# PE's order within an expert step: turn of h ahead of gate/up, down of the step before behind it

## The chip, the core and the metric

The kernel runs on one core of a Trainium2 chip. The metric is the device time of one execution in microseconds (us); of several runs the median counts. The engines are PE (TensorE, matmul), PEld (its weight loads), DVE (VectorE), ACT (ScalarE), POOL (GpSimd) and SP (SyncE, which here only issues DMAs). Each has its own queue of instructions, and they meet at semaphores.

## The reference, cut to what matters

Four phases follow each other: a latent attention, an expert layer, a rotary attention, and the same expert layer again. The change lies in the expert layer, which for 1024 tokens computes:

```
shared = silu(gu[:, :I_sh]) * gu[:, I_sh:] @ se_down_w.T      # all tokens
probs = softmax(x @ gate_w.T); weights, sel = top_k(probs, 4)
for each of 60 experts:                                      # I = 176, H = 256
    gu_e = x @ w13_e.T
    h = silu(gu_e[:, :I]) * gu_e[:, I:]
    acc += cw_e[:, None] * (h @ w2_e.T)
```

## The kernel before

All arithmetic is float32. The chosen token-expert pairs are sorted by expert and padded to slots of 32 rows (SLOT). One step works on 4 slots at once (LANES = 4), each in its own group of 32 rows of the 128, each with the weights of its own expert; there are 47 steps (STEPS) in either expert phase. The whole of the steps is written out as straight code for each engine, one helper per piece, called in a loop over k that Python unrolls. The order of those calls is the order of the engine's queue.

What one step k consists of:

- GpSimd gathers 128 rows of x with an indirect DMA (`gather`, L958) four steps ahead, and scatters the result rows (`scatter`, L1305).
- PE turns x with two transposes (`turn_x`, L1329, signals x_turned). VectorE copies the turned x from PSUM (`copy_x`, L1464, xgT_done).
- Lane 0 reads its expert's weights straight from a ring of 16 entries (RING) that SyncE fills by DMA (L948, L949; `confirm_expert`, L954, raises w_ready). Lanes 1 to 3 can't share an instruction with lane 0, so their weights are copied to lane buffers of depth 3: VectorE copies lanes 1 and 2 (`near_up`, L1473, of w13; `near_down`, L1482, of w2), ScalarE lane 3 (`far_up`, L1409; `far_down`, L1417). Which ring entry a lane needs is a number in the SBUF tile `row`; `value_load` reads it into a register (TENSOR_LOAD; L1395 in `lane_entry`, L1335 in PE's `gate_up`).
- PE multiplies gate and up (`gate_up`, L1342 for lane 0 and L1347 for the others, signals gu_done).
- ScalarE takes SiLU of the gate half (`silu`, L1425, silu_done), VectorE multiplies it with the up half and the routing weight (`gate`, L1490, h_done).
- PE turns h (`turn_h`, L1358, h_turned), ScalarE copies it from PSUM (`copy_h`, L1431, hT_done), PE multiplies down (`down`, L1370 and L1375, down_done), ScalarE copies y (`copy_y`, L1439, y_done).

PSUM banks, h, turned x and turned h are double buffered. SyncE loads the next expert into a ring entry when down_done shows that its last reader is through.

PE's order in pass k of the loop is turn_x(k+1), gate_up(k), turn_h(k-1), down(k-2). ScalarE's is silu(k), copy_h(k-1), far_down(k), copy_y(k-2), far_up(k+2). VectorE's is copy_x(k+1), near_up(k+1), gate(k), near_down(k).

A semaphore wait can stand in an instruction itself, as with the first transpose of `turn_h`, or in an instruction of the queue ahead of it (EVENT_SEMAPHORE, or a register operation) where there are more waits than one.

Of the kernel before, what the change touches and what calls it, by code (L numbers as in the profile page):

```python
# [889 lines left out]
def experts(nc, g, a, tag, before, run, out):  # L890

    with ExitStack() as ctx:
# [374 lines left out]
        with ExitStack() as inner:  # L1267
# [18 lines left out]
            with nc.Block() as block:  # L1286
# [11 lines left out]
                @block.gpsimd  # L1298
                def _(pool):
                    pool.memset(h[:, :, :], 0.0).then_inc(h_cleared, 1)  # L1300

                    def scatter(k):

                        pool.wait_ge(y_done, before_this + k + 1)
                        pool.indirect_dma_start(g["y_dram"], bass.IndirectOffsetOnAxis(ap=dest[:, k:k + 1].bitcast(U32), axis=0),  # L1305
                                                y[:, k % YD, :], None,
                                                bounds_check=TOK * K - 1, oob_is_err=False,
                                                ).then_inc(y_stored[k % YD], 16)

                    for k in range(XD, STEPS + 8):  # L1310
                        if k < STEPS:
                            pool.wait_ge(x_turned, before_this + k - XD + 1)
                            gather(pool, k)
                        if 0 <= k - 8 < STEPS:
                            scatter(k - 8)
                    for j in range(YD):
                        pool.wait_ge(y_stored[j], 16 * (earlier(j, YD) + uses(j, YD)))

                @block.tensor
                def _(pe):  # L1320
                    at = {}

                    def turn_x(k):
                        j = k % XD
                        pe.wait_ge(x_gathered[j], 16 * (k // XD + 1 + earlier(j, XD)))
                        if k >= 2:
                            pe.wait_ge(xgT_done, before_this + k - 1)
                        for c in range(DC):
                            last = pe.transpose(TX[k % 2][:, c * P:(c + 1) * P], xg[:, j, c * P:(c + 1) * P],  # L1329
                                                g["ident"][:, :])  # L1330
                        last.then_inc(x_turned, 1)

                    def gate_up(k):

                        at[k] = pe.value_load(row[0:1, LANES * k:LANES * k + 1], min_val=1, max_val=E) & (RING - 1)  # L1335
                        pe.wait_ge(near13, before_this + k + 1)
                        pe.wait_ge(far13, before_this + k + 1)
                        pe.wait_ge(xgT_done, before_this + k + 1)
                        if k >= 2:
                            pe.wait_ge(h_done, before_this + k - 1)  # L1340
                        for c in range(DC):
                            pe.matmul(G[k % 2][0:SLOT, 0:2 * INTER], xgT[:, k % 2, c, 0:SLOT],  # L1342
                                      w13[:, bass.ds(at[k], 1), c, :].rearrange("p a n -> p (a n)"),
                                      start=(c == 0), stop=(c == DC - 1))
                            for lane in range(1, LANES):
                                rows = slice(lane * SLOT, (lane + 1) * SLOT)
                                last = pe.matmul(G[k % 2][rows, 0:2 * INTER], xgT[:, k % 2, c, rows],  # L1347
                                                 lane13[:, k % LANE_DEPTH, lane - 1, c, :],
                                                 start=(c == 0), stop=(c == DC - 1),
                                                 tile_position=(0, lane * SLOT))  # L1350
                        last.then_inc(gu_done, 1)

                    def turn_h(k):
                        pe.wait_ge(h_done, before_this + k + 1)
                        if k >= 2:
                            pe.wait_ge(hT_done, before_this + k - 1)
                        for c in range(2):
                            last = pe.transpose(TH[k % 2][0:IC, c * P:(c + 1) * P], h[:, k % 2, c * IC:(c + 1) * IC],  # L1358
                                                g["ident"][:, :])
                        last.then_inc(h_turned, 1)  # L1360

                    def down(k):

                        pe.wait_ge(near2, before_this + k + 1)
                        pe.wait_ge(far2, before_this + k + 1)
                        pe.wait_ge(hT_done, before_this + k + 1)
                        if k >= 2:
                            pe.wait_ge(y_done, before_this + k - 1)
                        for c in range(2):
                            pe.matmul(Y[k % 2][0:SLOT, 0:D], hT[:, k % 2, c, 0:SLOT],  # L1370
                                      w2[:, bass.ds(at[k], 1), c, :].rearrange("p a n -> p (a n)"),
                                      start=(c == 0), stop=(c == 1))
                            for lane in range(1, LANES):
                                rows = slice(lane * SLOT, (lane + 1) * SLOT)
                                last = pe.matmul(Y[k % 2][rows, 0:D], hT[:, k % 2, c, rows],  # L1375
                                                 lane2[:, k % LANE_DEPTH, lane - 1, c, :],
                                                 start=(c == 0), stop=(c == 1),
                                                 tile_position=(0, lane * SLOT))
                        last.then_inc(down_done, 1)
                        del at[k]  # L1380

                    turn_x(0)
                    for k in range(STEPS + 2):
                        if k + 1 < STEPS:
                            turn_x(k + 1)
                        if k < STEPS:
                            gate_up(k)
                        if 0 <= k - 1 < STEPS:
                            turn_h(k - 1)
                        if k >= 2:  # L1390
                            down(k - 2)

                def lane_entry(eng, k, lane):

# [6 lines left out]
                def _(act):  # L1401
                    at = {}

                    def far_up(k):

                        at[k] = lane_entry(act, k, LANES - 1)
                        if k >= LANE_DEPTH:
                            act.wait_ge(gu_done, before_this + k - LANE_DEPTH + 1)
                        act.activation(lane13[:, k % LANE_DEPTH, COPIED - 1, :, :],  # L1409
                                       w13[:, bass.ds(at[k], 1), :, :].rearrange("p a c n -> p (a c) n"),  # L1410
                                       ACT.Copy).then_inc(far13, 1)
# [15 lines left out]
                    def copy_h(k):  # L1427
                        act.wait_ge(h_turned, before_this + k + 1)
                        if k >= 2:
                            act.wait_ge(down_done, k - 1)  # L1430
                        act.activation(hT[:, k % 2, :, :], TH[k % 2][0:IC, 0:D].rearrange("p (c n) -> p c n", c=2),  # L1431
                                       ACT.Copy).then_inc(hT_done, 1)

                    def copy_y(k):
                        j = k % YD
                        act.wait_ge(down_done, k + 1)
                        if k >= YD:
                            act.wait_ge(y_stored[j], 16 * (k // YD + earlier(j, YD)))
                        act.activation(y[:, j, :], Y[k % 2][:, 0:D], ACT.Copy).then_inc(y_done, 1)  # L1439

                    far_up(0)
                    far_up(1)
                    for k in range(STEPS + 2):
                        if k < STEPS:
                            silu(k)
                        if 0 <= k - 1 < STEPS:
                            copy_h(k - 1)
                        if k < STEPS:
                            far_down(k)
                        if k >= 2:  # L1450
                            copy_y(k - 2)
                        if k + 2 < STEPS:
                            far_up(k + 2)

                @block.vector
                def _(dve):
# [38 lines left out]
                    for k in range(STEPS):  # L1495
                        if k + 1 < STEPS:
                            copy_x(k + 1)
                            near_up(k + 1)
                        gate(k)
                        near_down(k)  # L1500


        with ExitStack() as inner:
# [123 lines left out]
```

## Time and profile before

| | us |
|---|---|
| runs of before | 960.78, 955.3, 956.14 (median 956.14) |
| the profiled execution | 958.45 |
| its span, first to last instruction | 956.7 |
| PE busy in the span | 839.0 |
| mean granted clock of PE | 0.946 |

A line of a timeline gives the start in us from the span's start, the length in us, engine, source line, operation, output<-inputs, and in brackets how long the engine sat idle before it and what ended that; the last is inferred from semaphore events. A line of an instruction group gives count, shortest/median/longest length in ns, and the start of the first and the last one. "DVEq" and "PEldq" are instructions that the queue of VectorE and of PE executes itself (register reads and operations, semaphore checks). PEclk is the share of TensorE's full clock that was granted. float32 matmuls are done in several passes, so one gate/up of a step shows four L1342 records of PE, and down four L1370 records.

### The profile page before, as it was taken

Reading aid. Unit: us, or ns where it says so; the run is one execution under the profiler, and the core shown is the slowest. Engines: PE = TensorE matmul, PEld = TensorE weight load, DVE = VectorE, ACT = ScalarE, POOL = GpSimd, SP = SyncE. Lnnn points to the kernel's source line nnn. Section 1 sums busy time; section 2 is a strip of 40 time slices with the busy share of each in tenths; the row PEclk is TensorE's granted clock in tenths of the full one; section 3 lists DMA queues with packets and bytes.
Section 4 is the critical chain, followed back from the end, with each engine's and each line's share of the span. In section 5 each row is a group of like instructions: output and inputs, shape, how many; then the busy total and the mean of one; then the engine's idle time right before and its main releaser. Section 6 shows DMA issues by size and latency. Waiting matters only on the chain. (4 is left out here: it accounts for less than half of the span.)

```text
span 956.7 us, 22482 instructions
## 1 busy us (share of the span) xinstructions
PE 839.0 (88%) x6384; PEld 493.1 (52%) x6384; DVE 566.5 (59%) x1450; ACT 423.8 (44%) x1178; POOL 415.6 (43%) x437
## 2 busy tenths in 40 slices
PE   4889999999699799989948799999699799988948
PEld 4556566666545433333326577777545434333327
DVE  3355455545276177766728576776386177766726
ACT  2354444444122177656720455455222176665720
POOL 1032132323126557766621365565226457766620
PEclk9999999999789799999979899999789799999979
DMA  8400000000106859999014000000107869999015
GB/s 314 185 2 1 0 0 0 0 1 1 45 1 189 207 177 301 298 303 261 31 35 143 1 1 1 0 0 1 45 1 187 215 179 304 293 292 266 30 36 185
DMA packets 49091, 108.32 MB, mean 113 GB/s; under 512 B 9741, under 2 KB 14795, under 8 KB 48481
## 3 DMA queue, kind: packets, MB, share of 16 engines
q1 hardware_dynamic: 39968, 90.31, 31.5%
q0 software_dynamic: 9024, 16.82, 6.2%
q8 instruction: 47, 0.77, 0.3%
q14 instruction: 52, 0.42, 0.1%
HBM read 99.47 MB, written 15.47 MB: 120 GB/s over the span
## 5 line engine op out<-in xcount | busy, mean ns | idle before, releaser
L692 POOL TENSOR_TENSOR prob<-prob,rinv 128x512 f32<-128x512 f32 (+1 forms) x128 | 105.3, 826 | 188.7 <-DVE rinv L836 188.2
L1342 PE MATMUL bank<-w,xgT 128*32 x376 | 133.2, 478 | 21.0 <-issue 9.8
L1473 DVE COPY lane<-w 128x704 f32 x188 | 93.1, 535 | 90.6 <-PE bank L1347 46.6
L1305 POOL DMA_INDIRECT y_rows<-y,dest x94 | 112.6, 1198 | 55.0 <-ACT y L1439 31.1
L1347 PE MATMUL bank<-lane,xgT 128*32 128x352 f32 x1128 | 134.6, 478 | 0.0
L958 POOL DMA_INDIRECT xg<-xn_rows,ids x94 | 98.3, 1045 | 71.8 <-ACT y L1439 24.9
L632 ACT ACTIVATE prob<-S,nmax 128x128 f32<-128x128 f32 (+1 forms) x256 | 104.9, 418 | 53.0 <-DVE nmax L830 52.3
L461 PE MATMUL S<-kT,qT 128*128 (+2 forms) x512 | 119.9, 344 | 6.1 <-ACT qT L611 4.5
L1409 ACT ACTIVATE lane<-w 128x704 f32 x94 | 74.2, 791 | 65.6 <-SPq L954 45.3
L1375 PE MATMUL bank<-lane,hTs 96*32 96x256 f32 x1128 | 99.6, 385 | 0.0
L1370 PE MATMUL bank<-w,hTs 96*32 x376 | 98.4, 385 | 0.0
L845 DVE COPY probT<-T 128x512 f32<-128x512 f32 (+1 forms) x128 | 70.3, 550 | 46.9 <-PE T L481 46.6
L1090 PE MATMUL bank<-xnT,w_se_up 128*128 128x512 f32 x192 | 90.7, 631 | 0.0
L830 DVE TENSOR_REDUCE nmax<-S 128x2 f32<-128x512 f32 (+1 forms) x128 | 71.1, 555 | 32.1 <-PE S L462 31.0
L461 PEld LDWEIGHTS S<-kT,qT 128*128 128x128 f32 x512 | 77.2, 191 | 16.9 <-issue 4.1
L1482 DVE COPY lane<-w 96x512 f32 x188 | 77.5, 451 | 0.0
L1342 PEld LDWEIGHTS bank<-w,xgT 128*32 128x32 f32 x376 | 34.4, 111 | 72.1 <-issue 72.1
L481 PE MATMUL T<-ident,prob 128*128 128x128 f32 x384 | 64.5, 278 | 5.9 <-POOL prob L692 3.2
L1533 PE MATMUL bank<-w_se_down,shT 128*128 128x256 f32 x192 | 46.3, 407 | 23.7 <-PEq L1286 23.7
L1053 POOL TENSOR_TENSOR shT<-sg,up 128x512 f32<-128x512 f32 x24 | 31.6, 1315 | 80.2 <-ACT up L1155 80.1
L1090 PEld LDWEIGHTS bank<-xnT,w_se_up 128*128 128x128 f32 x192 | 38.6, 205 | 46.4 <-issue 46.0
L481 PEld LDWEIGHTS T<-ident,prob 128*128 128x128 f32 x384 | 43.7, 141 | 33.0 <-issue 22.8
(183 smaller groups left out, 1479.4 us busy)
## 6 DMA issues: line engine op xcount, KB each, us to landing
w<-w_dram SPq DMA_DIRECT2D x120, 352.0 KB
w<-w_dram SPq DMA_DIRECT2D x120, 192.0 KB
yk<-y_rows SPq DMA_DIRECT2D x16, 512.0 KB, 4.8
w_wq_nopeT<-wq_nopeT_dram SPq DMA_DIRECT2D x1, 2048.0 KB, 9.2
w_wo_a<-wo_a_dram SPq DMA_DIRECT2D x1, 2048.0 KB, 15.7
xn_rows<-xn SPq DMA_DIRECT2D x2, 1024.0 KB, 4.4
w_se_up<-se_up_dram SPq DMA_DIRECT2D x1, 1536.0 KB, 19.0
xg<-xn_rows,ids POOLq DMA_INDIRECT x94
```

The source lines that it names most:

```text
L461: pe.matmul(to, qT[:, i, h, :], k_slice(b, i, h // 8), start=True, stop=True)
L481: last = pe.transpose(T[use.bank][:, at:at + P], prob[:, p % 4, j, kb * P:(kb + 1) * P], g["ident"][:, :])
L632: last = act.activation(prob[:, p % 4, j, 0:w], S[p % 4][:, j * 256:j * 256 + w], ACT.Exp, bias=nmax[:, i, h:h + 1], scale=1.0, accum_out= ...
L692: pool.tensor_tensor(prob[:, p % 4, :, 0:w], prob[:, p % 4, :, 0:w], rinv[:, i, 2 * p:2 * p + 2].unsqueeze(2).broadcast_to([P, 2, w]), ALU ...
L958: pool.indirect_dma_start(xg[:, k % STEP_DEPTH, :], None, g["xn_dram"], bass.IndirectOffsetOnAxis(ap=ids[:, k:k + 1].bitcast(U32), axis=0) ...
L1090: last = pe.matmul(bank[up_bank(n) + s][:, :], g["se_up"][:, c, col:col + P], g["xnT"][:, c, half * 512:(half + 1) * 512], start=(c == 0), ...
L1305: pool.indirect_dma_start(g["y_dram"], bass.IndirectOffsetOnAxis(ap=dest[:, k:k + 1].bitcast(U32), axis=0), y[:, k % YD, :], None, bounds_ ...
L1342: pe.matmul(G[k % 2][0:SLOT, 0:2 * INTER], xgT[:, k % 2, c, 0:SLOT], w13[:, bass.ds(at[k], 1), c, :].rearrange("p a n -> p (a n)"), start= ...
L1347: last = pe.matmul(G[k % 2][rows, 0:2 * INTER], xgT[:, k % 2, c, rows], lane13[:, k % LANE_DEPTH, lane - 1, c, :], start=(c == 0), stop=(c ...
L1370: pe.matmul(Y[k % 2][0:SLOT, 0:D], hT[:, k % 2, c, 0:SLOT], w2[:, bass.ds(at[k], 1), c, :].rearrange("p a n -> p (a n)"), start=(c == 0), ...
L1375: last = pe.matmul(Y[k % 2][rows, 0:D], hT[:, k % 2, c, rows], lane2[:, k % LANE_DEPTH, lane - 1, c, :], start=(c == 0), stop=(c == 1), ti ...
L1473: last = dve.tensor_copy(lane13[:, k % LANE_DEPTH, n, :, :], w13[:, bass.ds(e, 1), :, :].rearrange("p a c n -> p (a c) n"))
```

## The change

Only the order of the calls is altered, and what follows from it. PE: turn_x(k+1), turn_h(k-1), gate_up(k), down(k-1). ScalarE: copy_h(k-1), far_up(k+1), silu(k), far_down(k), copy_y(k-1). VectorE: near_down(k) now ahead of gate(k). GpSimd scatters y of step k-7 where it scattered that of k-8. The loops over the steps have one pass fewer at the end.

```diff
@@ GpSimd
-                    for k in range(XD, STEPS + 8):
+                    for k in range(XD, STEPS + 7):
...
-                        if 0 <= k - 8 < STEPS:
-                            scatter(k - 8)
+                        if 0 <= k - 7 < STEPS:
+                            scatter(k - 7)
@@ PE
-                    for k in range(STEPS + 2):
+                    for k in range(STEPS + 1):
                         if k + 1 < STEPS:
                             turn_x(k + 1)
+                        if k >= 1:
+                            turn_h(k - 1)
                         if k < STEPS:
                             gate_up(k)
-                        if 0 <= k - 1 < STEPS:
-                            turn_h(k - 1)
-                        if k >= 2:
-                            down(k - 2)
+                        if k >= 1:
+                            down(k - 1)
@@ ScalarE
                     far_up(0)
-                    far_up(1)
-                    for k in range(STEPS + 2):
+                    for k in range(STEPS + 1):
+                        if k >= 1:
+                            copy_h(k - 1)
+                        if k + 1 < STEPS:
+                            far_up(k + 1)
                         if k < STEPS:
                             silu(k)
-                        if 0 <= k - 1 < STEPS:
-                            copy_h(k - 1)
-                        if k < STEPS:
                             far_down(k)
-                        if k >= 2:
-                            copy_y(k - 2)
-                        if k + 2 < STEPS:
-                            far_up(k + 2)
+                        if k >= 1:
+                            copy_y(k - 1)
@@ VectorE
                         if k + 1 < STEPS:
                             copy_x(k + 1)
                             near_up(k + 1)
+                        near_down(k)
                         gate(k)
-                        near_down(k)
```

PE's queue before, from one turn of x to the turn of h that follows it (L1329 turn of x, L1335 register read, L1342 and L1347 gate/up, L1358 turn of h):

```order
L1329 MATMUL bank<-ident,xg 128x128 [waits xgT_done,x_gathered1]
L1329 MATMUL bank<-ident,xg 128x128
L1335 TENSOR_LOAD row
L1335 ISA x2
L1342 REGISTER_ALU [waits xgT_done,h_done,far13,near13]
L1342 ISA
L1342 MATMUL bank<-w,xgT 32x352
L1347 MATMUL bank<-lane,xgT 32x352 x3
L1342 ISA
L1342 MATMUL bank<-w,xgT 32x352
L1347 MATMUL bank<-lane,xgT 32x352 x3
L1358 MATMUL bank<-ident,h 96x128 [waits hT_done,h_done]
```

PE's queue in the changed kernel, from the same turn of x:

```order
L1329 MATMUL bank<-ident,xg 128x128 [waits xgT_done,x_gathered1]
L1329 MATMUL bank<-ident,xg 128x128
L1358 MATMUL bank<-ident,h 96x128 [waits hT_done,h_done]
L1358 MATMUL bank<-ident,h 96x128
L1335 TENSOR_LOAD row
L1335 ISA x2
L1342 REGISTER_ALU [waits xgT_done,h_done,far13,near13]
L1342 ISA
L1342 MATMUL bank<-w,xgT 32x352
L1347 MATMUL bank<-lane,xgT 32x352 x3
L1342 ISA
L1342 MATMUL bank<-w,xgT 32x352
```

The turn of h, with its wait for h_done, has moved from behind gate/up to ahead of the register read of gate/up.

VectorE's queue before, from the lane copies of w13 (L1473) on (L1490 is gate, L1482 the lane copies of w2):

```order
L1473 REGISTER_ALU [waits gu_done,w_ready1]
L1473 ISA
L1473 COPY lane<-w 128x704
L1473 REGISTER_ALU
L1473 ISA
L1473 COPY lane<-w 128x704
L1490 SCALAR_TENSOR_TENSOR h<-bank,wts,act_g 128x176 [waits h_turned,silu_done]
L1482 ISA
L1482 COPY lane<-w 96x512
L1482 ISA
L1482 COPY lane<-w 96x512
```

And in the changed kernel, whose lines are L1471, L1488 and L1480:

```order
L1471 REGISTER_ALU [waits gu_done,w_ready1]
L1471 ISA
L1471 COPY lane<-w 128x704
L1471 REGISTER_ALU
L1471 ISA
L1471 COPY lane<-w 128x704
L1480 ISA
L1480 COPY lane<-w 96x512
L1480 ISA
L1480 COPY lane<-w 96x512
L1488 SCALAR_TENSOR_TENSOR h<-bank,wts,act_g 128x176 [waits h_turned,silu_done]
```

Gate stands behind both lane copies of w2.

## Rows read from the trace of the kernel before

**Rows 1.** Windows: length, busy us (count) of PE PEld DVE ACT POOL; PEclk, DMA, GB/s.

```profile
338.00:427.00 89.00, 84.75 (x992) 33.50 (x984) 65.89 (x167) 61.45 (x136) 60.62 (x55) 1.00 0.95 277
850.00:856.00 6.00, 4.78 (x60) 1.89 (x56) 3.50 (x10) 3.75 (x9) 3.39 (x4) 1.00 1.04 280
```

**Rows 2.** Instructions of gate/up (two stretches) and of copy_y (first stretch).

```profile
L1342 PE MATMUL bank<-w,xgT x188: 459/459/794, 334.4 to 483.3; 128*32 x188
...
L1342 PE MATMUL bank<-w,xgT x188: 459/459/797, 764.0 to 913.7; 128*32 x188
...
L1439 ACT ACTIVATE y<-bank x47: 372/383/385, 343.2 to 487.4; 128x256 f32<-128x256 f32 x47
```

**Rows 3.** Timeline of PE, one period, first stretch.

```profile
466.74 0.44 PE L1329 MATMUL bank<-ident,xg 128*128 128x128 f32 x2
467.11 0.48 PE L1342 MATMUL bank<-w,xgT 128*32 x1
...
468.02 0.46 PE L1342 MATMUL bank<-w,xgT 128*32 x1
...
468.44 0.42 PE L1358 MATMUL bank<-ident,h 128*96 128x128 f32 x2
468.79 0.40 PE L1370 MATMUL bank<-w,hTs 96*32 x1
...
469.79 0.44 PE L1329 MATMUL bank<-ident,xg 128*128 128x128 f32 x2
```

**Rows 4.** Timeline of PE, turns of x nine periods apart.

```profile
343.03 0.44 PE L1329 MATMUL bank<-ident,xg 128*128 128x128 f32 x2
...
370.81 0.44 PE L1329 MATMUL bank<-ident,xg 128*128 128x128 f32 x2
```

**Rows 5.** Timeline of VectorE around the same period.

```profile
468.74 0.99 DVE L1473 COPY lane<-w 128x704 f32 x2 [0.60 <-PE bank L1347]
469.65 0.39 DVE L1490 SCALAR_TENSOR_TENSOR h<-bank,wts,act_g 128x176 f32<-128x176 f32 x1
469.97 0.90 DVE L1482 COPY lane<-w 96x512 f32 x2
470.79 0.40 DVE L1464 COPY xgT<-bank 128x256 f32<-128x256 f32 x1
471.79 0.67 DVE L1473 COPY lane<-w 128x704 f32 x1 [0.59 <-PE bank L1347]
```

**Rows 6.** Register reads of VectorE's queue, 470.20 to 470.55 us.

```profile
L1395 DVEq TENSOR_LOAD <-row x1: 305/305/305, 470.3 to 470.3; - x1
```

**Rows 7.** What stands behind a waiting instruction: timeline and queue, VectorE and PE.

```profile
337.35 0.40 DVE L1490 SCALAR_TENSOR_TENSOR h<-bank,wts,act_g 128x176 f32<-128x176 f32 x1 [1.95 <-ACT act_g L1425]
L1482 DVEq FUSED_REGOPS  x1: 57/57/57, 337.4 to 337.4; - x1
...
484.17 0.40 DVE L1490 SCALAR_TENSOR_TENSOR h<-bank,wts,act_g 128x176 f32<-128x176 f32 x1 [1.21 <-ACT act_g L1425]
484.49 0.75 DVE L1482 COPY lane<-w 96x512 f32 x2
L1366 PEldq EVENT_SEMAPHORE  x1: 51/51/51, 484.6 to 484.6; - x1
```

**Rows 8.** PE's register read and its gate/up, 334.7 us and 404.1 us.

```profile
L1335 PEldq TENSOR_LOAD <-row x1: 317/317/317, 334.8 to 334.8; - x1
...
L1342 PEldq FUSED_REGOPS  x1: 46/46/46, 335.6 to 335.6; - x1
...
L1335 PEldq TENSOR_LOAD <-row x1: 304/304/304, 404.1 to 404.1; - x1
...
405.46 0.48 PE L1342 MATMUL bank<-w,xgT 128*32 x1
```

**Rows 9.** Timeline of ScalarE around the same period.

```profile
467.64 0.79 ACT L1409 ACTIVATE lane<-w 128x704 f32 x1 [0.38 <-issue]
468.57 0.32 ACT L1425 ACTIVATE act_g<-bank 128x176 f32<-128x176 f32 x1
```

## Prediction

> **What bounds the kernel now.** I read the page's busy line first; it puts PE far ahead of the others, but an average says little of one stage, so the windows over the expert steps come next: there PE is busy for 84.75 of 89 us, at a granted clock of 1.00 [rows 1]. PE sets the pace, and the next question is what one step consists of. The instructions of the gate/up line give the length of each stretch: 188 records, four passes to a step, so 47 steps, from 334.4 to 483.3 us in the first stretch and from 764.0 to 913.7 us in the second [rows 2]. The last record is the fourth pass of its step and starts 0.91 us after the first pass (467.11 to 468.02 in PE's timeline, four passes 0.30 apart), so from the first gate/up to the last it is 148.0 us and 148.8 us for 46 periods.
>
> PE's timeline shows one period: turn of x at 466.74, gate/up at 467.11, turn of h at 468.44, down at 468.79, next turn of x at 469.79 [rows 3]. That is 0.37 + 1.32 + 0.35 + 1.00 = 3.05 us with nothing waited for. Nine periods from 343.03 to 370.81 average 3.09 us [rows 4], so small irregularities cost 0.04. 46 times 3.09 is 142.1 us; the other 6 to 7 us of each stretch are steps that waited for weights or for a stored y.
>
> VectorE has idle time, but look at where: its timeline shows 0.60 us idle, the two lane copies of w13 at 468.74, gate at 469.65, the two lane copies of w2 at 469.97, the copy of x at 470.79, 0.59 idle again, and the next w13 copies at 471.79, 3.05 after the last [rows 5]. The lane copies begin 2.00 us after PE began the turn of x (469.79 to 471.79). The row blames PE's L1347 for the idle time; but near_up(k+1) waits for the gate/up of k-2, long done. What lies there is the reading of two table entries into registers: VectorE's queue starts the first TENSOR_LOAD at 470.3, 0.5 after the turn of x began, which is when its result (0.44 long) is there [rows 6]. So both reads, about 1.5 us, come after the wait for x_turned, and not ahead of it. In short: VectorE needs 2.00 us from turn of x to the w13 copies whatever else it has to do.
>
> The rule behind it decides this case, so I looked for it elsewhere. Gate started at 337.35 after 1.95 us of waiting, and the register operation queued behind it started at 337.4, though it needs nothing from gate. At the end of the stretch the last gate ran from 484.17 for 0.40 us, to 484.57, and PE's queue did the semaphore check that stands behind the last turn of h at 484.6, while PE was still busy with an earlier down [rows 7]. On both engines, then, a waiting instruction stops the queue behind it, register reads included; once its semaphore is there the queue runs ahead of the engine.
>
> **The change part by part.** Nothing is added or removed; the same instructions stand in another order, and one pass of the loop fewer drains the end. Three things follow.
>
> (a) PE: turn of h(k-1) now stands between turn of x and gate/up(k), and the TENSOR_LOAD of gate/up stands behind it. Before, h had from the end of its gate/up until after the next gate/up: a whole period. Now gate/up(k) can't even begin to read its register before h(k-1) is there. From the read to the matmul: at 334.8 the read, at 335.6 the last register operation, and a matmul can start 0.1 behind that, 0.95 in all; from the third step on one more semaphore check of 51 ns and its gap belong to it, 1.05 [rows 8]. An upper bound is 404.1 to 405.46, 1.3, where the queue also stood behind running matmuls. I take 1.05, the sum of the parts, plus 0.05 for the semaphore [rows 7]: gate/up starts 1.10 after gate ends.
>
> (b) VectorE: the two w2 copies move ahead of gate, so h comes later by their length. From the first of them to what follows it is 0.82 us (469.97 to 470.79) and, by the 0.75 us form at the end, 0.67 [rows 5, 7]. I take 0.74. Gate itself is 0.39, and w13 copies to their successor 0.91.
>
> (c) ScalarE: copy of h, far w13 copy, SiLU, far w2 copy, copy of y. SiLU can start at the end of gate/up (467.11 to 468.57, 1.46) [rows 3, 9]. The far w13 copy in front of it reads its register behind the copy of h, as it did behind the copy of y; there it began 0.38 idle us after the end of that 0.38 us copy, and is 0.79 long [rows 9]. The copy of h begins at about S+0.85 (S being the start of the turn of x), the far copy at S+1.6, and it ends at S+2.4, before gate/up(k) does (S+2.7, below). So SiLU isn't late, and its result is there at 1.46 + 0.32 = 1.78 after gate/up began, while VectorE reaches gate later than that (below). Cost: nothing, covered by VectorE's chain. GpSimd's scatter moves one pass earlier, as y does; same distance, nothing.
>
> The chain, from turn of x(k+1) at time S: w13 copies at S+2.00, w2 copies at +0.91, gate at +0.74, its end at +0.39, gate/up(k+1) at +1.10, down(k) at +1.32, turn of x(k+3) at +1.00. The sum is 7.46, and it spans two periods, since turn of x(k+2) is issued in between. One period is 3.73 us, plus the 0.04 of irregularities: 3.77. In that period gate/up(k) starts about S+1.4, SiLU ends at S+3.2, and VectorE begins gate at S+3.65: consistent with (c). PE then idles 0.7 us in each period, after the turn of h.
>
> The clock: PE would be busy 3.05 of 3.77, 81%. A stretch of before with 4.78 of 6 us (80%) kept a clock of 1.00 [rows 1]. So I count no clock loss.
>
> What the slower pace hides: the waits for weights and y. A pace of 3.77 asks less of the DMA engines per microsecond, so of the 148.0 us the 6 us of waits go. New stretches: 46 x 3.77 = 173.4, against 148.0 and 148.8: +25.4 and +24.6. The end is shorter: before, 5.0 us from the last gate/up (482.4) to the last copy of y (487.4) [rows 2]; now down(45) 1.32 to 2.32, turn and copy of h to 3.3, down and copy of y from 4.4, so 0.6 less, twice: -1.2. Sum +48.8 us. The profiled execution took 958.45 us around its span of 956.7, which would become 1007.3; the median of the runs is 956.14, and with it I predict 1005 us.
>
> **The rivals.** (R1) The queues run past a waiting instruction. Then register reads are done early, w13 copies start at S+0.8, h is ready before PE wants it, PE keeps 3.09, and as down comes one step earlier the ring's slots come free earlier and the 5.9 and 6.7 us of waits go: -5.9 -6.7 -1.2 = -13.8, 942 us. This is the side "not slower", and it decides from the point where h(k) is ready within 0.37 of the next turn of x. For it: PE is bound by its own work now. Against it: rows 6 and 7 and the constant 2.00.
> The Trainium skill ("Perfetto Trace Analysis", Per-engine timelines) puts the semaphore wait of an engine instruction in a wait queue and has the sequencer ready for the next one; by that rule R1 would hold, and 942 us. The trace here speaks against it, 337.35 and 337.4 in rows 7.
>
> (R2) Only (b) bites, because PE's register read is out of the way in time (it was issued during down before). Then 1.10 becomes 0.05 + 0.35, the sum 6.76, a period 3.38 + 0.04: 157.3, +9.3 +8.5 -1.2 = +16.6, 973 us. Against it: the read stands behind the turn of h in PE's order.
>
> (R3) A further wait on ScalarE: far w13 copies are now made one step ahead, not two, in front of SiLU, and a late weight holds SiLU. At a period of 4.0 to 4.2 (184.0 to 193.2 us a stretch) the sum is +70.0 to +88.4, 1026 to 1045 us. Against it: the waits for weights shrink with the pace.
>
> (R4) The clock falls in part. The matmul passes went from 0.46 to 0.79 us at their longest [rows 2], so 2.32 us of gate/up and down would be about 4.2 at the lower level (1.2 of 2.4 GHz), a period 4.7; with half the steps so, +43 on the forecast, 1048 us.
>
> **How the numbers follow.** Forecast, periods of 3.6 to 3.95 (989 to 1022 us; the bounds of (a) and (b) move a period by 0.1 and 0.04 either way, the rest is irregularities of more or less than 0.04): 0.62. R3 0.15, R2 0.10, R4 0.08, R1 0.05. The range 972 to 1032 holds the forecast, R2 and the near part of R3, some 0.8. A measurement tells about 1% from no change: faster 0.05 (R1), same 0.02, slower 0.93.
>
> **What would show it.** Right: the gate/up line lasts some 174 us in each stretch; PE waits ahead of gate/up for 0.7 us per step; w13 copies still start 2.00 after the turn of x and gate about 1.65 behind them; PE's TENSOR_LOAD directly follows gate's end. Wrong: PE's read begins before h is done (R2), VectorE's reads begin before the turn of x ends (R1), idle time ahead of SiLU (R3), a clock of 0.5 (R4).

## The result and the profile after

The changed kernel takes 1005.31 us (median of 4 runs, 1002.61 to 1005.87), the kernel before on the same chip 958.46 us (955.3 to 963.99). The ratio is 1.0488 (95% interval 1.045 to 1.0525), 46.9 us slower. The profiled execution took 1005.08 us around a span of 1003.2.

The page of the changed kernel, busy time of each engine:

```profile
PE 829.2 (83%) x6384; PEld 505.0 (50%) x6384; DVE 566.9 (57%) x1450; ACT 437.0 (44%) x1178; POOL 414.5 (41%) x437
```

PE is busy for 829.2 us, 10 less than in the table of before, in a span 46.5 us longer. So no work was added; PE waits. Where it waits is seen in the instructions of the gate/up line in the two stretches of expert steps (as [rows 2]):

```profile
L1342 PE MATMUL bank<-w,xgT x188: 459/459/791, 335.0 to 508.5; 128*32 x188
...
L1342 PE MATMUL bank<-w,xgT x188: 459/459/794, 788.6 to 962.5; 128*32 x188
```

From 335.0 to 508.5 and from 788.6 to 962.5 us, 173.5 and 173.9 us long; before it was 148.9 and 149.7. That is +24.6 and +24.2, 48.8 together; the end of the kernel behind the second stretch takes 40.7 us instead of 43.0, and what lies ahead of and between the stretches is the same within 0.6. All of the loss is in these two stretches. Taking the 0.9 us of the last step's passes off, a period is 172.6 / 46 = 3.75 us, where it was 3.22.

One period in PE's timeline (answers to [rows 3]; the lines of the other lanes and some passes are left out):

```profile
461.60 0.44 PE L1329 MATMUL bank<-ident,xg 128*128 128x128 f32 x2
462.04 0.42 PE L1358 MATMUL bank<-ident,h 128*96 128x128 f32 x2
463.25 0.48 PE L1342 MATMUL bank<-w,xgT 128*32 x1 [0.79 <-DVE xgT L1462]
...
464.45 0.38 PE L1370 MATMUL bank<-w,hTs 96*32 x1
...
465.44 0.44 PE L1329 MATMUL bank<-ident,xg 128*128 128x128 f32 x2
465.71 0.38 PE L1358 MATMUL bank<-ident,h 128*96 128x128 f32 x2
...
466.67 0.48 PE L1342 MATMUL bank<-w,xgT 128*32 x1 [0.57 <-DVE xgT L1462]
```

PE idles ahead of each gate/up, 0.79 and 0.57 us; the rest of the step is closer packed than before: down starts 1.20 us after gate/up (463.25 to 464.45), the turn of x 0.99 after down. The label "DVE xgT" on the idle time is the profile's guess at the last of several semaphores; what really ended it is seen on VectorE (as [rows 5]):

```profile
462.07 0.42 DVE L1462 COPY xgT<-bank 128x256 f32<-128x256 f32 x1
463.58 1.00 DVE L1471 COPY lane<-w 128x704 f32 x2 [1.09 <-issue]
464.50 0.75 DVE L1480 COPY lane<-w 96x512 f32 x2
465.17 0.39 DVE L1488 SCALAR_TENSOR_TENSOR h<-bank,wts,act_g 128x176 f32<-128x176 f32 x1
465.91 0.42 DVE L1462 COPY xgT<-bank 128x256 f32<-128x256 f32 x1 [0.35 <-PE bank L1329]
```

The turn of x began at 461.60, the w13 copies at 463.58 (+1.98), the w2 copies at 464.50 (+0.92), gate at 465.17 (+0.67), its end at 465.56. The reads of the two queues in the same period, VectorE's first and PE's:

```profile
L1395 DVEq TENSOR_LOAD <-row x1: 302/302/302, 462.1 to 462.1; - x1
...
L1335 PEldq TENSOR_LOAD <-row x1: 303/303/303, 465.6 to 465.6; - x1
```

VectorE's read starts at 462.1, 0.5 behind the turn of x; PE's starts at 465.6, when gate has ended (465.56), and gate/up at 466.67, 1.11 after that. The turn of h itself starts at 465.71, so h is hardly late for it: what is late is what stands behind it in the queue. Taken from the rows of each of periods 4 to 44 of both stretches (82 of them), PE's read began 0.05 us after the end of gate in every one.

ScalarE in this period (as [rows 9]):

```profile
463.27 0.79 ACT L1409 ACTIVATE lane<-w 128x704 f32 x1 [0.39 <-issue]
464.70 0.32 ACT L1425 ACTIVATE act_g<-bank 128x176 f32<-128x176 f32 x1 [0.65 <-PE bank L1347]
```

SiLU waits for PE and ends at 465.02, 0.15 us before VectorE gets to gate. It is not late here, though the margin is smaller than I had written (its end is S+3.42, not S+3.2, with S at 461.60). Over the 82 periods SiLU ended 1.77 us after gate/up began in every one, so nothing on ScalarE held it up; the median margin to gate is 0.34 us.

The windows over a stretch (as [rows 1]):

```profile
440.00:480.00 40.00, 31.72 (x394) 14.43 (x392) 25.80 (x66) 25.51 (x54) 24.14 (x22) 1.00 0.49 138
```

PE is busy for 31.72 of 40 us, 79%, at a clock of 1.00. Over the whole of the two stretches (335 to 508 and 789 to 962 us) the granted clock is 0.99 and 0.98.

### The profile page after: what moved, and what is told of

It reads as the page before. It is cut to its first block and busy times, and to the rows that moved or that the text cites. A ratio compares the mean times of both kernels' runs of the same rounds, so it can differ in the third digit from the quotient of the medians.

```text
span 1003.2 us, 22482 instructions
## 1 busy us (share of the span) xinstructions
PE 829.2 (83%) x6384; PEld 505.0 (50%) x6384; DVE 566.9 (57%) x1450; ACT 437.0 (44%) x1178; POOL 414.5 (41%) x437
## 5 line engine op out<-in xcount | busy, mean ns | idle before, releaser
L1342 PE MATMUL bank<-w,xgT 128*32 x376 | 131.9, 474 | 66.0 <-DVE xgT L1462 48.1
L1471 DVE COPY lane<-w 128x704 f32 x188 | 93.2, 535 | 133.6 <-SPq L954 73.8
L1347 PE MATMUL bank<-lane,xgT 128*32 128x352 f32 x1128 | 133.6, 476 | 0.0
L845 DVE COPY probT<-T 128x512 f32<-128x512 f32 (+1 forms) x128 | 70.3, 551 | 46.8 <-PE T L481 46.5
L1342 PEld LDWEIGHTS bank<-w,xgT 128*32 128x32 f32 x376 | 34.1, 110 | 121.2 <-issue 121.2
L1480 DVE COPY lane<-w 96x512 f32 x188 | 71.6, 419 | 0.0
L1370 PEld LDWEIGHTS bank<-w,hTs 96*32 96x32 f32 x376 | 41.3, 110 | 47.9 <-issue 32.6
```

Source lines behind the costliest of these rows:

```text
L1370: pe.matmul(Y[k % 2][0:SLOT, 0:D], hT[:, k % 2, c, 0:SLOT], w2[:, bass.ds(at[k], 1), c, :].rearrange("p a n -> p (a n)"), start=(c == 0), ...
L1471: last = dve.tensor_copy(lane13[:, k % LANE_DEPTH, n, :, :], w13[:, bass.ds(e, 1), :, :].rearrange("p a c n -> p (a c) n"))
```

## The experiments

The chain by the trace of the changed kernel is 2.00 + 0.91 + 0.67 + 0.39 + 1.10 + 1.20 + 0.98 = 7.25 us over two periods; each experiment takes a part away or makes it longer. There is a second, shorter chain that will matter: gate/up, SiLU, gate, and the next gate/up, which spans one period. "Period" below is the time from the first gate/up to the last of the first stretch, over 46. All runs:

| kernel | us (ratio to before, 95%) | period, us |
|---|---|---|
| gate_first | 972.5 (1.0136, 1.0088 to 1.0184) | 3.42 |
| pe_read_early | 969.9 (1.0109, 1.0061 to 1.0158) | 3.38 |
| both | 952.7 (0.9937, 0.9916 to 0.9958) | 3.18 |
| pe_extra_read | 1040.1 (1.0858, 1.0800 to 1.0916) | 4.10 |
| dve_read_early | 969.9 (1.0127, 1.0073 to 1.0182) | 3.39 |
| dve_extra_read | 1040.5 (1.0891, 1.0821 to 1.0960) | 4.00 |
| before_pe_extra_read | 987.5 (1.0306, 1.0252 to 1.0360) | 3.56 |
| before_dve_early | 958.5 (0.9996, 0.9966 to 1.0026) | 3.30 |
| reads_pe_dve | 950.2 (0.9917, 0.9881 to 0.9953) | 3.15 |
| reads_all | 950.1 (0.9918, 0.9891 to 0.9945) | 3.09 |
| reads_behind | 948.3 (0.9917, 0.9889 to 0.9946) | 3.10 |
| less_dma | 920.0 (0.9607, 0.9560 to 0.9654) | 2.85 |

**gate_first.** VectorE's order of before:

```diff
-                        near_down(k)
                         gate(k)
+                        near_down(k)
```

> The changed kernel with VectorE's order of before (gate ahead of the two w2 lane copies), all else changed. My theory: the chain from turn of x over VectorE to gate/up spans two periods; in the trace of the changed kernel its parts are 2.00 + 0.91 + 0.67 + 0.39 + 1.10 + 1.20 + 0.98 = 7.25 us, and the period 3.76 (0.13 of it irregularities). Without the 0.67 it is 6.58, a period 3.29 + 0.13 = 3.42, 46 of them 157.3 us per stretch, so 31 us less in all: 974 us. Rival A: only PE's order costs, VectorE's change is harmless: 1005 us as now. Rival B: each period pays the 0.67 in full (a chain of one period, not two): 62 us less, 943 us.

Its gate/up instructions in the first stretch:

```profile
L1342 PE MATMUL bank<-w,xgT x188: 459/459/794, 334.5 to 492.7; 128*32 x188
```

334.5 to 492.7, less 0.9, is 157.3 us for 46 periods, the number expected. Undoing the move of gate on VectorE takes 33 us off, so rival A (VectorE's change is harmless) falls. That the period fell by half of the 0.67 us, though, does not decide between a chain of two periods and one of one (rival B), because the chain through SiLU stops it at nearly the same value. SiLU and gate, one period:

```profile
469.77 0.32 ACT L1425 ACTIVATE act_g<-bank 128x176 f32<-128x176 f32 x1 [0.32 <-PE bank L1347]
```

```profile
470.12 0.40 DVE L1488 SCALAR_TENSOR_TENSOR h<-bank,wts,act_g 128x176 f32<-128x176 f32 x1
```

SiLU ends at 470.09 and gate starts at 470.12. In 56 of the 82 periods gate follows SiLU by less than 0.05 us, and no period is shorter than 3.31, which is the length of that chain (see dve_read_early), against 6.58 / 2 = 3.29 of the other.

**pe_read_early.** PE reads ahead of the turn of h:

```diff
                             turn_x(k + 1)
+                        if k < STEPS:
+                            read_entry(k)      # at[k] = pe.value_load(...)
                         if k >= 1:
                             turn_h(k - 1)
...
                     def gate_up(k):
-                        at[k] = pe.value_load(row[0:1, LANES * k:LANES * k + 1], ...) & (RING - 1)
```

> The changed kernel with one thing else: PE reads the ring entry of gate/up ahead of the turn of h and its wait, not behind it. My theory: the read (TENSOR_LOAD start to the next queue instruction, 0.65 us) leaves the chain, 7.25 becomes 6.60, a period 3.30 + 0.13 = 3.43, 30 us less in all: 975 us; gate/up then starts 0.45 after gate ends. Rival A: what costs is that h is wanted earlier, the read is hidden: 1005 us as now. Rival B (a waiting instruction does not hold the queue): the same, no change.

35 us less than the changed kernel, where 30 were expected. The same instructions are executed and the turn of h waits for the same h; only the read no longer stands behind it. Gate/up now starts 0.46 us after gate ends, where it was 1.10 (least values). Both of this run's rivals fall.

This run also shows the two periods. SiLU ends well before gate here (0.61 us, median of the 82 periods), so its chain is out of the way. Single periods vary, from 2.77 to 4.39 us; but the least time of two periods in a row (from one turn of x to the next but one) is 6.58 us, and in the changed kernel it is 7.23: 0.65 less, one whole read for two periods. In the changed kernel too single periods go down to 3.31, but no two in a row stay under 7.23, next to the 7.25 of the chain.

**both.** The two edits together.

> Both edits at once: gate ahead of the w2 lane copies, PE's read ahead of the turn of h. My theory: the chain is 2.00 + 0.91 + 0.39 + 0.45 + 1.20 + 0.98 = 5.93, a period 2.97 + some 0.1 = 3.07, 141 us per stretch: 942 to 950 us, a bit faster than before (958), the upper end if waits for weights come back with the faster pace. Rival A: a third thing, ScalarE's order or the transfers of weights, holds the period at 3.2 or more: 955 us or more.

The gate/up instructions of its first stretch:

```profile
L1344 PE MATMUL bank<-w,xgT x188: 459/459/794, 335.7 to 483.0; 128*32 x188
```

952.7, outside the 942 to 950 expected and short of the rival's 955. The median period is 3.06, the mean 3.18, with single steps of up to 4.7 us: in this stretch VectorE and ScalarE wait 8.8 and 5.9 us for weights, and ScalarE 14.0 us for stored y. What the transfers are worth is shown by less_dma. The two edits take 33 and 35 us alone and 53 together, so the shares don't add up.

**pe_extra_read.** One more read, its value unused:

```diff
+                        pe.value_load(row[0:1, LANES * k:LANES * k + 1], min_val=1, max_val=E)
                         at[k] = pe.value_load(row[0:1, LANES * k:LANES * k + 1], ...) & (RING - 1)
```

> The changed kernel with a second, unused register read (TENSOR_LOAD with its two register operations) ahead of the read of gate/up on PE, in every step. My theory: 0.65 us more in a chain that spans two periods, 0.33 per period, +30 us: 1035 us. Rival A: the chain spans one period: +60 us, 1065 us. Rival B: reads on PE are hidden: 1005 us.

The gate/up instructions of its first stretch:

```profile
L1343 PE MATMUL bank<-w,xgT x188: 459/459/794, 333.8 to 523.5; 128*32 x188
```

188.8 us from first to last gate/up against 172.6: 0.35 us more per period, for a read of 0.65. A chain of one period would have given 0.65, so rival A falls. The half is again no clean measure, since the chain through SiLU, 3.31, has the read in it too: 3.96, against (7.25 + 0.65) / 2 = 3.95. In 62 of the 82 periods gate follows SiLU by less than 0.05 us.

**dve_read_early.** VectorE's two reads of the next step ahead of the copy of x; the wait for the weights stays where it was:

```diff
                         if k + 1 < STEPS:
+                            read_near(k + 1)   # words[k + 1] = [dve.value_load(...) for lanes 1 and 2]
                             copy_x(k + 1)
                             near_up(k + 1)
```

> The changed kernel with one thing else: VectorE reads its two ring entries of the next step ahead of the copy of x and its wait for the turn of x, not behind it. My theory: the 2.00 us from turn of x to the w13 copies are those two reads, not work; they fall to about 1.2 (0.49 to the turned x, 0.33 copy of x, 0.25 register operations, or the reads held up a little by SiLU), and the chain from 7.25 to some 6.3. Then another chain takes over: gate/up to SiLU's end 1.77, gate 0.03 + 0.39, gate/up again 1.10 = 3.29 per period. So a period of 3.29 + 0.1 = 3.4, 33 us less: 972 us. Rival A (the 2.00 is fixed by the engine's own work or by PE, as the profile's label says): 1005 us. Rival B (no second chain): a period of 3.15, 950 us.

Timeline of VectorE, and then of ScalarE and PE, over one period:

```profile
469.61 0.42 DVE L1462 COPY xgT<-bank 128x256 f32<-128x256 f32 x1 [0.93 <-PE bank L1329]
469.95 0.95 DVE L1478 COPY lane<-w 128x704 f32 x2
471.58 0.40 DVE L1495 SCALAR_TENSOR_TENSOR h<-bank,wts,act_g 128x176 f32<-128x176 f32 x1
472.92 0.43 DVE L1462 COPY xgT<-bank 128x256 f32<-128x256 f32 x1 [0.93 <-PE bank L1329]
473.26 0.95 DVE L1478 COPY lane<-w 128x704 f32 x2
```

```profile
471.24 0.32 ACT L1425 ACTIVATE act_g<-bank 128x176 f32<-128x176 f32 x1 [0.32 <-PE bank L1347]
```

```profile
469.78 0.48 PE L1342 MATMUL bank<-w,xgT 128*32 x1 [0.46 <-issue]
473.09 0.48 PE L1342 MATMUL bank<-w,xgT 128*32 x1 [0.46 <-issue]
```

The w13 copies now start 0.34 us behind the copy of x; it was 1.51 behind it in the changed kernel (462.07 to 463.58). The reads have left that place, but they did not vanish: they now stand behind the wait of gate, and the copy of x starts 1.34 after gate does (471.58 to 472.92), 0.95 after the turn of x began instead of 0.47 (medians). From the turn of x to the w13 copies it is 1.29 us where it was 2.01, so 0.72 of the 2.00 went; had the 2.00 been VectorE's own work, as in rival A, none would have gone. And the second chain shows itself: gate/up 469.78, SiLU 471.24, its end 471.56, gate at 471.58, its end 471.98, gate/up at 473.09: 3.31 us, one period, which is also the median of both stretches. In 74 of the 82 periods gate follows SiLU by less than 0.05 us. Rival B, no second chain, falls.

**dve_extra_read.** A third read ahead of VectorE's two.

> The changed kernel with a third, unused register read ahead of VectorE's two, in every step. My theory: it lengthens the 2.00 us by its 0.62 us, in a chain that spans two periods: 0.31 per period, +28 us: 1034 us. Rival A (one period): +57 us. Rival B (VectorE has idle time enough, the read hides in it): 1005 us.

+35 us instead of +28; periods of 4.00 and 4.14 in the two stretches, 0.25 and 0.38 more for 0.62. That is about half its length; a chain of one period would have cost 57 us, a read that hides in VectorE's idle time nothing. The chain through SiLU has no read of VectorE in it, and SiLU ends 0.70 us before gate here (median). The least time of two periods in a row is 7.83 us, 0.60 more than the 7.23 of the changed kernel. With pe_read_early this is the clean evidence that the chain spans two periods.

**before_pe_extra_read.** The extra read in the kernel before.

> The kernel before with a second, unused register read ahead of gate/up's on PE, in every step. My theory: in the order of before nothing that PE's queue waits for is late, so the queue runs ahead of the engine and the read (0.65 us each, 94 of them) hides: within 3 us of before. Rival A (a read always costs its length on PE): +61 us. Rival B (half of it, as in the changed kernel): +30 us.

My expectation fell: +30 us. The two reads of PE's queue, and PE's timeline:

```profile
L1335 PEldq TENSOR_LOAD <-row x1: 303/303/303, 470.8 to 470.8; - x1
...
L1336 PEldq TENSOR_LOAD <-row x1: 302/302/302, 471.5 to 471.5; - x1
```

```profile
470.69 0.40 PE L1371 MATMUL bank<-w,hTs 96*32 x1
...
471.69 0.44 PE L1329 MATMUL bank<-ident,xg 128*128 128x128 f32 x2
472.63 0.48 PE L1343 MATMUL bank<-w,xgT 128*32 x1 [0.50 <-DVE xgT L1465]
...
474.31 0.40 PE L1371 MATMUL bank<-w,hTs 96*32 x1
```

PE's queue does not run far ahead, as I had assumed: it comes to the turn of x and the read only when down has begun (470.69, read at 470.8), and from there it needs 1.06 us and the extra 0.65, while the engine needs 1.37 (1.00 to the turn of x and 0.37 to gate/up). Gate/up waits 0.50 us, and this period is 3.62. It was nearly so in the kernel before: down at 468.79, the read at 468.9, gate/up at 470.16, 1.2 later with 1.06 needed:

```profile
L1335 PEldq TENSOR_LOAD <-row x1: 302/302/302, 468.9 to 468.9; - x1
```

The median period goes from 3.05 to 3.57, but the mean only from 3.22 to 3.56: the kernel before has single periods of up to 5.05 us, this run none over 3.69. So +30 us is the number of rival B, half of 94 reads of 0.65 (61 us), but not by its reason: it is no sign of a chain over two periods, since here the read holds up gate/up of its own step, without a wait for h.

**before_dve_early.** VectorE's reads early in the kernel before.

> The kernel before with VectorE's two reads ahead of the copy of x (the edit that took 35 us from the changed kernel). My theory: in the order of before PE's own work is the bound (period 3.05 by the timeline), VectorE's chain ends 0.6 us before it is wanted, so no change: within 4 us of before. Rival: the reads on VectorE cost in either order: 10 us or more faster.

958.5 against 957.8 us, ratio 0.9996. The edit that takes 35 us from the changed kernel does nothing here, as expected: VectorE's chain was not the bound before.

**reads_pe_dve.** gate first, PE's and VectorE's reads early.

> Gate first and PE's read early (as in 'both', 952.7 us), and VectorE's reads early too. My theory: no chain over h is longer than PE's own work in this order, 0.27 + 0.35 + 1.20 + 0.98 = 2.80 us; with irregularities 2.9, 133 us per stretch against 146.4 in 'both', but weights and gathered rows are some 35 MB per stretch at 290 GB/s, 120 us, and waits for weights come back: 137 to 142 us, 935 to 944 us in all. Rival A: transfers bound 'both' already, no gain: 950 to 955 us.

950.2: my 935 to 944 was missed, and the number is the rival's (950 to 955). The median period fell to 2.95, the mean only to 3.15. The intervals of this run and of both overlap, so a gain over both is not shown.

**reads_all.** ScalarE's read early too (ahead of the copy of h).

> As the last one, and ScalarE's read of its ring entry ahead of the copy of h too. My theory: ScalarE has some 0.4 us of slack per step, so its read costs little: within 4 us of the last one. Rival: ScalarE bounds at a period of 2.8 (its work is 0.38 + 0.79 + 0.30 + 0.62 + 0.38 us and 0.38 of read), and this one is 8 us or more faster.

950.1, no difference, as expected.

**reads_behind.** PE reads the entry of its next gate/up behind the present one:

```diff
                             gate_up(k)
+                        if k + 1 < STEPS:
+                            read_entry(k + 1)
                         if k >= 1:
                             down(k - 1)
```

> All reads early as in 'reads_all' (950.1 us), but PE reads the entry of its next gate/up between gate/up and down, where its queue is ahead of the engine, not between turn of x and turn of h. My theory: PE's own 2.80 us per period are reached where weights are there (median period 2.80 to 2.85, was 2.82 and 2.87), but the stretch ends when the weights have come, so little of it is left over: 944 to 950 us. Rival: the read is what still holds the mean of 3.13 per period; without it 2.9, 930 us.

948.3 us, ratio 0.9917 (0.9889 to 0.9946) to before: the best of the complete versions, but not told apart from the last two. The median periods are 2.91 and 2.84 us, not below the 2.81 and 2.87 of reads_all, so the place of PE's read no longer matters here. The windows of its first stretch, while weights are still coming and afterwards:

```profile
345.00:450.00 105.00, 96.48 (x1194) 42.88 (x1191) 80.65 (x200) 73.90 (x167) 71.94 (x67) 1.00 1.02 295
450.00:475.00 25.00, 24.86 (x320) 11.68 (x323) 21.19 (x53) 20.08 (x45) 14.77 (x14) 1.00 0.08 24
```

Up to 450 us the DMA engines are full (295 GB/s) and PE is busy for 96.48 of 105 us; behind that PE is busy for 24.86 of 25.

**less_dma.** The last one with less to fetch (from the ring's second round on only the first of the w13 chunks is loaded, so the rest is computed with old weights):

```diff
+            cs = slice(0, 1) if r >= RING else slice(0, DC)
-            sp.dma_start(w13[:, j, :, :], a["w13"][bass.ds(e, 1)]...
+            sp.dma_start(w13[:, j, cs, :], a["w13"][bass.ds(e, 1), :, cs, :]...
```

> 'reads_behind' with less to transfer: of the 44 experts that are loaded while the steps run, only the first half of w13 (176 of 544 KB less) is fetched, so the second half of their w13 is that of the expert that lay in the entry before. Nothing else is left out. My theory: transfers bound the stretch; with a third less of weights the waits go and the mean period falls to 2.85 to 2.9, 132 us per stretch against 142 to 146: 920 to 930 us. Rival (PE, VectorE or ScalarE bound it): the same as 'reads_behind' within 4 us.

Its window up to 450 us, with the columns of the one above:

```profile
345.00:450.00 105.00, 104.70 (x1348) 48.85 (x1340) 89.23 (x224) 84.84 (x187) 79.44 (x76) 1.00 0.79 227
```

920.0 us, and the median period is 2.77 in both stretches. PE is busy for 104.70 of 105 us at a DMA share of 0.79. With a third less to fetch the new order is PE's own work alone; with all of it, the transfers cost 28 us.

## Why the prediction was right, and where its steps were off

1. What bounds before (PE's own 3.05 us per period): before_dve_early fits it, as VectorE's reads are no bound there. But PE's queue was nearly a bound too; that "once its semaphore is there the queue runs ahead of the engine" holds for one group of matmuls only, and before_pe_extra_read shows 30 us where I expected none. The forecast did not rest on it, since in the new order the read waits for h and not for the queue's room.

2. Step (a), the read of PE behind the turn of h, 1.10 us from gate's end to gate/up: measured 1.10 at the least, 1.17 on average over the 82 periods; pe_read_early takes 35 us away, pe_extra_read adds 35 (in pe_extra_read the chain through SiLU would give as much). The Trainium skill ("Perfetto Trace Analysis", Per-engine timelines) has the sequencer free for the next instruction while an engine instruction waits; read that way, pe_read_early would have changed nothing, and it changed 35 us, so for a wait written into an instruction of PE the runs speak against it.

3. Step (b), the w2 copies ahead of gate: 0.74 taken, 0.67 at the least and 0.71 on average. gate_first shows what undoing it alone gives, 33 us; it is stopped there by the chain through SiLU.

4. Step (c), ScalarE costs nothing: right in that ScalarE never held SiLU up (its end is 1.77 us after the start of gate/up in all 82 periods), with a margin of 0.15 us in the period shown. But in 12 of the 82 periods (from the rows of ScalarE and VectorE of each) SiLU ended less than 0.05 before gate began, so the path through SiLU had a small part, which the prediction left out. The second chain through it (3.31 per period) is shown by dve_read_early, where it alone decides.

5. The chain spans two periods: shown by pe_read_early and dve_extra_read, where a read moved away or added changes the least time of two periods in a row by its whole length (-0.65, +0.60). The halves in gate_first and pe_extra_read agree with it, but the chain through SiLU would give the same.

6. Sizes. Gate/up to down was taken as 1.32 and is 1.20, down to turn of x 1.00 and is 0.98: the gate/up to turn of h interval of [rows 3] was used for another pair. The least values add up to 7.25 instead of 7.46. The irregularities were taken as 0.04 per period and are larger: on average 2.09 for the 2.00, 1.17 for the 1.10, 0.71 for the 0.67. With those it is 7.45, 3.72 per period. (As the parts lie end to end, their averages must add up to two periods; it is the least values, 7.25 against 7.23 measured for two periods in a row, that test the chain.) The first and last periods of a stretch are longer and bring the mean of all 46 to 3.75. That the sum met 1005 us within 1 us is luck: the chain was taken too long and the irregularities too small, the end gained more than forecast (point 8), and the kernel before was at 958.46 us in the comparison where 956.14 had been used. The forecast of the difference was 48.8 us, and 46.9 was measured.

7. The long waits for weights and y go at the slower pace, as forecast: the longest period in the changed kernel is 4.57 us at a median of 3.7, against 5.05 at a median of 3.05 before. R4 is out: the clock was 0.99 and 0.98 over the stretches. (Its own sum was a little high, as 2.32 us of passes that go from 0.46 to 0.79 are 4.0 and not 4.2.) R1 and R2 are out by (a), R3 by point 4: no late weight held SiLU.

8. The end: 0.6 us per stretch was expected. The last copy of y begins 4.6 us after the last gate/up where it was 5.0. Behind the second stretch 2.3 us are gained, of which this explains 0.4; the rest was not looked into.

## What to carry to other kernels

Count register reads (TENSOR_LOAD with its register operations) as work of the queue, and look at what they stand behind: a read behind a waiting instruction is paid in full after the wait, though the page shows neither as busy time. When an order is tightened so that an engine wants a result sooner, write down the whole chain round, the number of periods it spans, and what stands ahead of the producer on its engine; here two changes that look free, gate behind two copies and a read behind a transpose, made the loss, and undoing either gives 33 or 35 us back. The gain also stops where the next chain takes over, so look for that one before counting on a sum. The order itself did no harm: with gate ahead of the copies and the reads moved out of the waits (reads_behind, 948.3 us) it is 0.8% faster than the kernel before and 5.7% faster than the changed one, and another 3% lie in the bytes that it fetches (less_dma, 920.0). How much of the 0.8% PE's and ScalarE's early reads would give in the old order was not tried.

## What the runs showed of the hardware

- A read of one number into a register: TENSOR_LOAD takes 0.30 us on PE and on VectorE (0.28 on ScalarE) in the period shown of the changed kernel, and with the register operations behind it, 0.65 us on PE and 0.62 on VectorE to the next instruction of the queue. The Trainium skill ("DMA: Bandwidth & Descriptors", Latency and other measured facts) gives about 600 ns as the floor of a tensor_load; the instruction's own record here is half of that, and the whole sequence fits.
- PE's queue came to the instructions behind down only when down's first pass had begun: in the kernel before the read starts 0.15 us behind it and 0.85 ahead of the next turn of x (medians of 82 periods), and it is the same in the period shown of before_pe_extra_read. What limits it there (a length, and of what) stays open.
- Gate/up and down pack better next to each other: down begins 1.20 us after gate/up when it follows directly; with the turn of h between them, it is 1.32 to the turn and 0.35 more to down.
- The last weights arrived at nearly the same time in the slower and in the faster order (the last raise of w_ready, before and after the change):

```profile
L954 SPq EVENT_SEMAPHORE  x60: 17/17/17, 330.5 to 456.4; - x60
```

```profile
L954 SPq EVENT_SEMAPHORE  x60: 17/17/17, 331.2 to 456.7; - x60
```

That is at 456.4 and 456.7 us. From 345 to 450 us the DMA engines moved 295 GB/s before and 276 after, so the stream of weights hardly slowed with the steps. To the last gate/up it is then 26 us before and 51 after.
